# Transposed input of the second layer of a graph network: block transposes on VectorE and block-wise stores in place of TensorE transposes

## The diff under test

After GpSimd has written a pair's z_out in layer 0, VectorE transposes it in blocks of 32x32 into a new tile z_t, one slot later. SyncE stores z_t with four DMAs, one for each 32 partitions, to a new DRAM tensor hidden_t; they place the blocks so that a row block of hidden_t is the transposed pair, with runs of 128 elements. Layer 1 loads x_in from hidden_t, as layer 0 does from x_t. The TensorE transposes, the PSUM tile ps_t and the identity are gone. Because the blocks are 32 tokens wide, the columns of a row are in another order (quarter of the tokens, feature tile, token), and x_t is laid out in that order too. `hidden` itself is still stored row by row, for the residual. The first slot transposes a cleared buffer, and the last pair of layer 0 is transposed between the layers.

```diff
+QUADS = P // Q

 @block.sync
             def load_x(layer, row, b):
-                sp.dma_start(x_in[b][:], t_sources[layer][bass.ds(row, P), :]).then_inc(x_loaded[b], LOADED)
+                if layer > 0:
+                    src = hidden_t[bass.ds(row + P, P), :]
+                else:
+                    src = x_t[bass.ds(row, P), :]
+                sp.dma_start(x_in[b][:], src).then_inc(x_loaded[b], LOADED)
+
+            def store_zt(row):
+                for qd in range(QUADS):
+                    src = z_t[Q * qd:Q * qd + Q, :].rearrange("p (r k) -> p r k", r=HG)
+                    dst = hidden_t[bass.ds(row, P), qd * P:(qd + 1) * P].rearrange("(r p) k -> p r k", r=HG)
+                    sp.dma_start(dst, src).then_inc(zt_stored, LOADED)
...
                     if layer > 0:
-                        sp.wait_ge(stored[s.k % 2], s.ring(LOAD - PAIRS, 2, 1))
+                        sp.wait_ge(zt_stored, s.count(LOAD - PAIRS + 3, ZT_LOADED))
...
+                if s.layer == 0:
+                    sp.wait_ge(zt_ready, s.count(1) + ZT_CREDIT)
+                    sp.sem_inc(passed, 1)
+                    store_zt(s.pair(0)[1])
                 sp.wait_ge(out_ready, s.count(1) + Z_CREDIT)
...
+            def last_zt(layer):
+                sp.wait_ge(zt_ready, PAIRS + 1 + ZT_CREDIT)
+                store_zt(PAIRS * P)

 @block.tensor
-            def transpose_x(b):
-                for t in range(KT):
-                    last = nc.tensor.transpose(ps_t[:, t * P:(t + 1) * P], x_in[b][:, t * P:(t + 1) * P], idn[:])
-                last.then_inc(t_done, 1)
...
-                if s.has(AHEAD) and s.pair(AHEAD)[0] > 0:
-                    pe.wait_ge(ident_in, LOADED)
-                    pe.wait_ge(x_loaded[s.k % 4], s.ring(AHEAD, 4))
-                    pe.wait_ge(xt_kept, s.count(AHEAD))
-                    transpose_x(s.k % 4)

 @block.scalar
             def keep_xh(par, p, src):
-                nc.scalar.copy(xt_h[par][:, :, p * P:(p + 1) * P],
-                               src[:].rearrange("p (t c) -> p t c", t=KT)).then_inc(xh_kept, 1)
+                nc.scalar.copy(xt_h[par][:, :, p * P:(p + 1) * P].rearrange("p t (q c) -> p t q c", q=QUADS),
+                               src[:].rearrange("p (q t c) -> p t q c", q=QUADS, t=KT)).then_inc(xh_kept, 1)
...
-                if s.pair(AHEAD + plus)[0] > 0:
-                    act.wait_ge(t_done, s.count(AHEAD + plus + 1 - PAIRS))
-                    keep_xh((k // GROUP) % 2, k % GROUP, ps_t)
-                else:
-                    act.wait_ge(v_done, s.count(plus + 1))
-                    act.wait_ge(x_loaded[k % 4], s.ring(AHEAD + plus, 4))
-                    keep_xh((k // GROUP) % 2, k % GROUP, x_in[k % 4])
+                act.wait_ge(v_done, s.count(plus + 1))
+                act.wait_ge(x_loaded[k % 4], s.ring(AHEAD + plus, 4))
+                keep_xh((k // GROUP) % 2, k % GROUP, x_in[k % 4])

 @block.vector
             (keep_xl: the same new order of columns)
+            def transpose_z(b):
+                nc.vector.transpose(z_t[:].rearrange("p (r t c) -> p t r c", r=HG, t=KT),
+                                    z_out[b][:].rearrange("p (t r c) -> p t r c", r=HG, t=KT)).then_inc(zt_ready, 1)
...
                     subtract_max(s.count(3), steps + 3)
+                if s.layer == 0:
+                    dve.wait_ge(out_ready, s.count(0) + Z_CREDIT)
+                    dve.wait_ge(zt_stored, s.count(1, ZT_LOADED))
+                    transpose_z(1 - b)
                 if s.has(1) and v_ahead(s, 1):
                     keep_v(s, 1)
...
+            def last_zt(layer):
+                dve.wait_ge(out_ready, PAIRS + Z_CREDIT)
+                dve.wait_ge(zt_stored, ZT_LOADED * (PAIRS + 1))
+                transpose_z((PAIRS - 1) % 2)

 @block.gpsimd
                 pool.wait_ge(stored[b], s.ring(-2, 2, 1))
+                if s.layer == 0:
+                    pool.wait_ge(zt_ready, s.count(0) + ZT_CREDIT)
```

More of the change, by code:

```diff
@@ L64, with gnn_kernel @@
 LOADED = 16
-def gnn_kernel(nc, x, x_t, adj, ident, eye, weights, out):
+def gnn_kernel(nc, x, x_t, adj, eye, weights, out):
     ctx = ExitStack()
@@ L80, in gnn_kernel @@
         hidden = nc.dram_tensor("hidden", [PAIRS * P, E], FP32, kind="Internal").ap()
+        hidden_t = nc.dram_tensor("hidden_t", [(PAIRS + 1) * P, E], FP32, kind="Internal").ap()
         sources = [x, hidden]
-        t_sources = [x_t, hidden]
         targets = [hidden, out]
@@ L95, in gnn_kernel @@
         b_p = sb("b_p", [P, LAYERS, E])
-        idn = sb("idn", [P, P])
         adj_i = sb("adj_i", [P, NODES], INT32)
@@ L115, in gnn_kernel @@
         z_out = [sb(f"z_out{b}", [P, E]) for b in range(2)]
+        z_t = sb("z_t", [P, E])
         red = sb("red", [P, H * HALVES])
@@ L129, in gnn_kernel @@
         ps_v = pb("ps_v", [P, E])
-        ps_t = pb("ps_t", [P, KT * P])
         ps_y = pb("ps_y", [P, E])
         ps_z = pb("ps_z", [P, E])
-        ident_in = sem("ident_in")
         const_in = sem("const_in")
@@ L152, in gnn_kernel @@
         v_done = sem("v_done")
-        t_done = sem("t_done")
+        zt_blank = sem("zt_blank")
+        zt_ready = sem("zt_ready")
+        zt_stored = sem("zt_stored")
         s_done = sem("s_done")
@@ L175, in gnn_kernel @@
         out_ready = sem("out_ready")
-        V_CREDIT = YL_CREDIT = Z_CREDIT = 1
+        V_CREDIT = YL_CREDIT = Z_CREDIT = ZT_CREDIT = 1
+        ZT_LOADED = QUADS * LOADED
         SOFTMAX_STEPS = 4
@@ L297, in _ @@
             sp.dma_start(x_res[0][:], sources[0][0:P, :]).then_inc(res_loaded[0], LOADED)
-            sp.dma_start(idn[:], ident).then_inc(ident_in, LOADED)
             wait_qk_split(sp, 0)
@@ L337, in slot @@
                     load_w_rest(s.layer + 1)
-            run_slots(sp, slot, loops=LOOPS - 1)
+            def last_zt(layer):
+                sp.wait_ge(zt_ready, PAIRS + 1 + ZT_CREDIT)
+                store_zt(PAIRS * P)
+            run_slots(sp, slot, between=last_zt, loops=LOOPS - 1)
             for b in range(2):
@@ L651, in keep_xl @@
                 cols = slice(p * P, (p + 1) * P)
-                nc.vector.tensor_tensor(xt_l[par][:, :, cols], src[:].rearrange("p (t c) -> p t c", t=KT),
-                                        xt_h[par][:, :, cols].bitcast(FP32), ALU.subtract).then_inc(xt_kept, 1)
+                nc.vector.tensor_tensor(xt_l[par][:, :, cols].rearrange("p t (q c) -> p t q c", q=QUADS),
+                                        src[:].rearrange("p (q t c) -> p t q c", q=QUADS, t=KT),
+                                        xt_h[par][:, :, cols].bitcast(FP32).rearrange("p t (q c) -> p t q c", q=QUADS),
+                                        ALU.subtract).then_inc(xt_kept, 1)
+            def transpose_z(b):
+                nc.vector.transpose(z_t[:].rearrange("p (r t c) -> p t r c", r=HG, t=KT),
+                                    z_out[b][:].rearrange("p (t r c) -> p t r c", r=HG, t=KT)).then_inc(zt_ready, 1)
             def low_part(low, stage, high):
                 return nc.vector.tensor_tensor(low, stage, high.bitcast(FP32), ALU.subtract)
+            nc.vector.memset(z_out[1][:], 0.0).then_inc(zt_blank, 1)
+            dve.sem_inc(zt_ready, ZT_CREDIT)
+            dve.sem_inc(zt_stored, ZT_LOADED)
             dve.sem_inc(v_kept, V_CREDIT)
@@ L693, in _ @@
             transpose_p(0)
+            dve.wait_ge(zt_blank, 1)
             def keep_next_xl(s, plus):
@@ L698, in keep_next_xl @@
                 dve.wait_ge(xh_kept, s.count(AHEAD + plus + 1))
-                keep_xl((k // GROUP) % 2, k % GROUP, ps_t if s.pair(AHEAD + plus)[0] > 0 else x_in[k % 4])
+                keep_xl((k // GROUP) % 2, k % GROUP, x_in[k % 4])
             def v_early(s, plus):
@@ L747, in slot @@
                 nc.vector.bn_aggr(mean_var[:], stats[:]).then_inc(var_ready, 1)
-            run_slots(dve, slot)
+            def last_zt(layer):
+                dve.wait_ge(out_ready, PAIRS + Z_CREDIT)
+                dve.wait_ge(zt_stored, ZT_LOADED * (PAIRS + 1))
+                transpose_z((PAIRS - 1) % 2)
+            run_slots(dve, slot, between=last_zt)
         @block.gpsimd
@@ L810, in slot, with after_zt @@
                     low_part(wp_l[:], w_stage[:, :, E:2 * E], wp_h[:]).then_inc(wp_low, 1)
-            run_slots(pool, slot)
+            def after_zt(layer):
+                pool.wait_ge(zt_ready, PAIRS + 1 + ZT_CREDIT)
+            run_slots(pool, slot, between=after_zt)
 def kernel(x, adj, L0_gnn_Wqkv, L0_gnn_bqkv, L0_gnn_Wproj, L0_gnn_bproj,
@@ L829 @@
         give("x", np.asarray(x).reshape(GRAPHS * NODES, E)),
-        give("x_t", np.asarray(x).reshape(PAIRS, P, KT, P).transpose(0, 3, 2, 1).reshape(PAIRS * P, E)),
+        give("x_t", np.asarray(x).reshape(PAIRS, QUADS, Q, KT, P).transpose(0, 4, 1, 3, 2).reshape(PAIRS * P, E)),
         give("adj", np.asarray(adj)),
-        give("ident", np.eye(P, dtype=np.float32)),
```

## What the kernel has to compute

```python
def _gnn(x, Wqkv, bqkv, Wproj, bproj, adj):          # x: (128, 64, 512), H = 16
    qkv = (x @ Wqkv + bqkv).reshape(b, n, 3, h, dh)
    q, k, v = jnp.transpose(qkv, (2, 0, 3, 1, 4))
    mask = adj + jnp.eye(n, dtype=adj.dtype) > 0
    scores = jnp.einsum('bhnd,bhmd->bhnm', q, k) / sqrt(dh)
    scores = jnp.where(mask[None, None], scores, jnp.finfo(scores.dtype).min)
    attn = jax.nn.softmax(scores, axis=-1)
    y = jnp.einsum('bhnm,bhmd->bhnd', attn, v)
    return jnp.transpose(y, (0, 2, 1, 3)).reshape(b, n, e) @ Wproj + bproj

x = _layernorm(x + _gnn(x, layer 0 weights, adj))
x = _layernorm(x + _gnn(x, layer 1 weights, adj))
```

## Baseline

| what | before |
| --- | --- |
| time, median of 3 runs | 1933.74 us |
| span of the profiled execution | 1929.5 us |
| TensorE matmul busy | 1862.1 us (97%), 14592 matmuls |
| VectorE busy | 1612.7 us (84%) |
| ScalarE busy | 1289.6 us (67%) |
| GpSimd busy | 672.8 us (35%) |
| share of TensorE in the chain that ended last | 89% |
| VectorE in that chain | 5% |
| DMA packets' time, share of 16 engines' span | 17.3% |
| xt_l in 200 to 900 us, from x_in (SBUF) | 1038 ns mean |
| xt_l in 1100 to 1800 us, from ps_t (PSUM) | 691 ns mean |

### One profiled run, no edit

One profiled execution on the slowest core, in us unless ns is written; L12 is line 12 of the kernel. 1 busy time (PEld: TensorE's weight loads), 2 busy tenths in 40 slices (PEclk: granted clock), 3 DMA queues, 4 the chain that ended last, 5 costly groups with the idle time before them and its releaser, 6 DMA issues.

```text
span 1929.5 us, 39467 instructions
## 1 busy us (share of the span) xinstructions
PE 1862.1 (97%) x14592; PEld 1421.1 (74%) x14592; DVE 1612.7 (84%) x2314; ACT 1289.6 (67%) x2059; POOL 672.8 (35%) x779
## 2 busy tenths in 40 slices
PE   7899999999999999999999999999999999999996
PEld 5677777777777777777767777777777777777774
DVE  4888888888888898887888888888788878888887
ACT  6676666666667676667767667666666666676663
POOL 1333333433333433334443333333333333333334
PEclk9999999999999999999999999999999999999998
DMA  5111111111211111112211111111121111111111
GB/s 183 34 50 56 61 50 50 66 51 50 67 50 50 67 50 50 61 56 93 94 50 50 57 60 50 56 61 50 50 66 51 50 50 57 59 50 60 40 34 45
DMA packets 63835, 112.66 MB, mean 58 GB/s; under 512 B 8768, under 2 KB 10944, under 8 KB 63680
## 3 DMA queue, kind: packets, MB, share of 16 engines
q1 hardware_dynamic: 63680, 110.27, 17.3%
HBM read 76.69 MB, written 33.55 MB: 57 GB/s over the span
## 4 chain that ended last, share of the span: by engine, by line
PE 89%; DVE 5%; ACT 3%; issue 2%; POOL 0%; DMA 0%; POOLq 0%; DVEq 0%; SPq 0%
PE ps_qk L348 13%; PE ps_qk L349 12%; PE ps_qk L350 12%; PE ps_s L375 10%; PE ps_z L348 6%; PE ps_z L350 6%; PE ps_z L349 6%; PE ps_v L348 6%; PE ps_v L349 6%; PE ps_v L350 6%; PE ps_y L454 5%; ACT e_s L505 2%; PE ps_t L355 1%; DVE xt_l L652 1%; DVE y_l L724 1%
## 5 line engine op out<-in xcount | busy, mean ns | idle before, releaser
L505 ACT ACTIVATE e_s<-t_s 32x512 f32<-32x512 f32 x1024 | 644.6, 629 | 279.3 <-DVE t_s L634 268.5
L348 PE MATMUL ps_qk<-xt_h,wqk_l 128*128 128x512 f32 x1024 | 416.6, 407 | 21.5 <-issue 11.8
L349 PE MATMUL ps_qk<-xt_l,wqk_h 128*128 128x512 f32 x1024 | 406.6, 397 | 0.0
L350 PE MATMUL ps_qk<-xt_h,wqk_h 128*128 128x512 f32 x1024 | 406.1, 397 | 0.0
L798 POOL TENSOR_SCALAR var_eps<-mean_var 128x1 f32<-128x1 f32 x128 | 29.6, 231 | 951.9 <-DVE mean_var L747 951.9
L493 ACT COPY k_x<-k_t 32x512 f32<-32x512 f32 x512 | 316.1, 617 | 41.1 <-PE ps_s L375 35.8
L755 POOL TENSOR_TENSOR e_s<-e_s,row_inv 128x1024 f32<-128x1024 f32 x128 | 246.4, 1925 | 217.8 <-DVE row_inv L641 217.8
L646 DVE STREAM_TRANSPOSE p_t<-e_s 64x1024 f32<-64x1024 f32 x256 | 316.4, 1236 | 4.5 <-POOL e_s L755 2.7
L348 PEld LDWEIGHTS ps_qk<-xt_h,wqk_l 128*128 128x128 f32 x1024 | 193.2, 189 | 88.5 <-issue 36.2
L375 PE MATMUL ps_s<-k_x,q_t 128*32 128x256 f32 x4096 | 247.1, 382 | 0.8 <-ACT q_t L482 0.8
L348 PE MATMUL ps_z<-wp_h,y_l 128*128 128x512 f32 x512 | 209.7, 409 | 29.4 <-DVE y_l L724 27.2
(11 more groups left out here) (50 smaller groups left out, 2570.2 us busy)
## 6 DMA issues: line engine op xcount, KB each, us to landing
x_in<-x_t SPq DMA_DIRECT2D x64, 256.0 KB, 2.8
x_res<-x SPq DMA_DIRECT2D x64, 256.0 KB, 2.9
hidden<-z_out SPq DMA_DIRECT2D x64, 256.0 KB, 2.1
x_in<-hidden SPq DMA_DIRECT2D x64, 256.0 KB, 2.7
x_res<-hidden SPq DMA_DIRECT2D x64, 256.0 KB, 2.7
out<-z_out SPq DMA_DIRECT2D x64, 256.0 KB, 2.1
w_stage<-wqkv SPq DMA_DIRECT2D x4, 1024.0 KB, 7.0
w_stage<-wqkv SPq DMA_DIRECT2D x4, 512.0 KB, 4.5
```

Of the source, the lines that this page charges most:

```text
L348: nc.tensor.matmul(ps, lhs_l(t), rhs_h(t), start=(t == 0), stop=False)
L349: nc.tensor.matmul(ps, lhs_h(t), rhs_l(t), start=False, stop=False)
L350: last = nc.tensor.matmul(ps, lhs_h(t), rhs_h(t), start=False, stop=(t == KT - 1))
L505: last = nc.scalar.activation(e[r_m:r_m + Q, :, nh, :], t[r_n:r_n + Q, :, mh, :], ACT.Exp, scale=SCALE)
```

## A guess before measuring

The prediction took TensorE, busy 97% of the time, to bound both layers. From 1933.7 us it took 11 for layer 1, added 10 for layer 0 and 2.5 for the layer change: about 1935 us, range 1917 to 1951.

## Measured

The kernel now needs 1.0% less time.

The changed kernel takes 1914.38 us (median of 4 runs, 1910.91 to 1915.28), the kernel before 1933.22 us beside it. The ratio is 0.9898, 95% interval 0.9884 to 0.9912: about 19 us faster, just outside the range that was given.

A forecast was written before the change was run, and what follows sets the result against it.

The forecast's parts named there:

- 16 groups x 0.65, 10 us lost: Layer 0: in one slot per group of four, the new VectorE transpose delays y_l and TensorE by its full 0.65 us.
- 64 x 0.17, 11 us gained: Layer 1: without TensorE transposes it takes layer 0's rhythm, 0.17 us a slot quicker, 11 us gained.
- 38 us in all if TensorE had nothing else to wait for: Layer 1: upper limit from removing four TensorE transposes per slot, 0.15 us each, 0.6 us a slot.
- about 2.5 us once: Layer change: VectorE waits for the last normalised pair, estimated to cost about 2.5 us once.
- The stores, nothing: Block-wise stores to hidden_t: 512-byte runs on queues 17% busy, with most of a slot to land; no cost counted.
- a way to faster: Layer 1 gives back most of the 38 us of removed TensorE transposes; the kernel takes near 1915 us.
- my way to slower: Layer 0: the VectorE delay reaches TensorE in two more slots of each group, another 21 us, 1956 us.

## Afterwards

### Why the prediction was wrong, point by point

I forecast 1935 us (1917 to 1951) as a gain of 11 us in layer 1 paid back in layer 0 and at the layer change. The kernel took 1914.4 us, against 1933.2 before.

**The main cause.** VectorE and GpSimd hold each other up in the third slot of every group of four: VectorE's xt_l (the low part of a later pair's transposed input, which needs ScalarE's high part xt_h) and GpSimd's normalisation of the softmax e_s. Whichever starts second is held up by the other. In layer 0 of the kernel before, GpSimd went first, xt_l took 1.78 us on average instead of 0.69, and y_l, the low part that TensorE's output projection waits for, came late behind it: TensorE waited 9.6 us in 700 us for it. The new transpose makes xt_l win.

It does so in a roundabout way. It takes 0.70 us of VectorE in the slot ahead. VectorE's wait for TensorE's ps_v at the start of the third slot takes that up (1.62 us before, 0.80 after), but GpSimd's work behind VectorE's statistics comes later, and four small copies of the softmax sums on VectorE run against it: 1.59 us instead of 0.81. So VectorE's reciprocal, which releases GpSimd, comes 0.78 us later; ScalarE's xt_h is then there already, xt_l goes first in 0.69 us, y_l ends 1.08 us earlier relative to ps_v, and TensorE's wait for it is gone. With the sums kept in PSUM in the changed kernel the copies took 0.79 us, and the collision came back in layer 0 with the transpose still there (xt_l 1.77 us, 14.53 us a slot against 14.34).

Put alone into layer 0 of the kernel before, that transpose took the time from 1933.6 to 1921.3 us; cut to 32 columns in the changed kernel, it took the time from 1914.4 back to 1932.7; put into layer 1 too, where it does nothing useful, it took the time to 1902.3. With no extra VectorE work at all, but GpSimd made to wait until xt_l is written, the kernel before took 1926.7 us and the changed one 1902.8.

The Trainium skill, "SBUF — State Buffer", section "Who interferes with whom", says that a VectorE instruction with two SBUF inputs contends with a GpSimd instruction that reads SBUF, and that the issue order decides who blocks. The traces agree: xt_l takes 1.73 us when it starts 0.73 us behind e_s, and ends 0.55 us after it, and e_s takes 2.45 us when it starts 0.02 us behind xt_l; with one input in PSUM, as in layer 1 of the kernel before, xt_l takes 0.69 us beside a running e_s.

**Layer 0, "16 groups x 0.65, 10 us lost": wrong, and the step that failed.** Layer 0 gained 13.0 us. I had found the right slot (TensorE waits for y_l once in a group) and the right length (0.65 us estimated, 0.70 measured), and held that VectorE is behind in that slot, so that y_l gets later by the whole transpose. Neither half holds. In that slot, too, VectorE waits for ps_v and swallows the 0.70 us. And what made y_l late was not VectorE's work but a collision, 1.09 us of xt_l's 1.78 us on average, whose loser depends on when VectorE's reciprocal comes; the transpose flipped it, and y_l came earlier. I had the sign of it in hand and didn't use it: xt_l took 1038 ns from SBUF in layer 0 and 691 from PSUM in layer 1. The first is a mean of 12 very long ones, one in each group, and mostly short ones of 0.7 to 0.8.

**Layer 1, "64 x 0.17, 11 us gained": right.** Layer 1 did take over layer 0's old rhythm: 14.70 us a slot before, 14.52 after, 14.54 in the old layer 0; from its first statistics to its 64th it gained 8.7 us. It took over its flaw too: TensorE, which waited for no y_l in the middle of layer 1 before, waits 8.6 us in 700 there now. That is why not more came: with the collision taken away, layer 1 takes 14.37 us a slot.

**"38 us in all if TensorE had nothing else to wait for": too much.** Without the y_l wait a slot of layer 1 takes 14.70 us with the four TensorE transposes (the kernel before) and 14.37 without (the changed kernel with the added GpSimd wait). That is 0.33 us a slot and 21 us in all, not 0.6 and 38. The traces show where the rest goes, though no run isolates it. Counted from the start of each matmul to the start of the next, the transposes take 0.55 us a slot. Without them the 32 score matmuls of a slot take 1.85 us instead of 1.73 (their weight loads come after idle time 49 times in 700 us, 15.8 us in all, instead of 36 times and 6.0 us), the matmuls of the attention's output 0.03 us more, and those of ps_z 0.06 us more.

**The layer change, "about 2.5 us once": the wait is there, the cost is not.** VectorE does wait 2.43 us for the last z_out. But from the last statistics of layer 0 to the first of layer 1 it is 18.2 us before and 18.3 after. TensorE's longest wait there was 3.8 us, for y_l, before, and 4.2 us, for v_s, after.

**The stores, nothing: right.** The DMA queue's share rose from 17.3 to 22.0%, the stores land in 1.7 us, and the kernel before with the transpose alone, without the stores, had a layer 0 of 14.31 us a slot, against 14.34 with them.

**The start: not foreseen.** The first statistics come 3.8 us later. The added clearing of z_out (0.48 us) and the first slot's transpose (0.70 us) lie ahead of them. In the other kernels they come at 71.5 to 73.3 us, with 70.9 before, and at 72.0 in the kernel before with the GpSimd wait alone, which has neither; so a part differs from run to run. It was not taken apart.

**A number that was met by luck.** I named a way to faster, near 1915 us, by which layer 1 gives back most of its 38 us. The time is right, the way is not: layer 1 gave 8.7 us, and most of the gain is layer 0's. Both that way and my way to slower, 1956 us, also lay outside the range that I gave.

**What stays open.** Taking the collision away gives layer 0 of the kernel before 0.14 us a slot (7.1 us from the first statistics to the 64th), the transpose gives 0.20 to 0.23 (13.0 to 14.5 us). Some 4 to 7 us of layer 0's 13 are therefore not explained by this collision alone. With the added wait the weight loads of ps_z wait for y_l in the fourth slot of a group too, 5.0 us in 48 slots, which is 0.10 us a slot; with the transpose they don't. That may be the rest, but no run isolates it.

### What to carry to other kernels

Where VectorE and GpSimd both work on SBUF, look for a line whose duration has two values. Then find which engine started first in each case, before you price added VectorE work by its length. Work added ahead of such a race can flip it and gain time, and so can a wait on the engine that has time to spare: here one GpSimd wait was worth 12 us in the changed kernel and 7 in the kernel before. Ask also what added work delays on other engines: the 0.70 us themselves fell into a wait, and acted only by what GpSimd then did later. A layer that runs the same slot program as another is a good price list for a change, flaws included.

### What the runs showed of the hardware that was not expected

- A gain can rest on 0.02 us: in the changed layer 0, xt_l starts 0.02 to 0.16 us ahead of GpSimd's e_s in the 12 groups. Cutting the VectorE transpose by 0.5 us lost that lead and 18 us. Where xt_l came 0.08 us behind instead (one group of layer 1, with the transpose put in there too), it took 2.38 us.
- Four VectorE copies of 32x32 take 0.73 us undisturbed and 2.22 to 2.24 us against two GpSimd instructions in a row (z_out, then the residual's bias), far more than their own length; with their source in PSUM they took 0.79 us in every slot. Taking away all delays of the copies gained nothing in all, and in layer 0 it brought back the collision that counts.
- A block transpose of 128x512 on VectorE took 0.70 to 0.71 us in every slot of the changed kernel, also in the 3 of 65 beside which GpSimd worked.
